# Block number loaded behind the one-hot tiles, and relative ids made one item ahead, in the sum stage of a two-layer graph network

## What was changed

The block number is loaded behind the one-hot tiles, directly ahead of the addition that uses it, where before it was loaded between rel and the tiles. Rel of item k+1 is made at the start of step k, ahead of the one-hot tiles of item k. The wait that guards rel's buffer is now on VectorE's own tiles (s_hot_b), and the wait on TensorE (s_sum), which guards the tiles' buffer, stands ahead of the tiles.

```diff
--- before.py
+++ after.py
@@ -999,21 +999,29 @@
 
         @block.vector
         def _(dve):
+            def within(i, c):
+                k = i * SLOTS + c
+                s = c % SLOTS
+                dve.wait_ge(rec_in[s], after(i, c, 16))
+                at_least(dve, s_hot_b, k - DEPTH + 1)
+                at_least(dve, s_apart, k - DEPTH + 1)
+                nc.vector.tensor_scalar(rel[:, c % DEPTH, :], rec[:, s, :, RW - 1], g.b128[:, SRC, bass.ds(k, 1)], None, ALU.subtract).then_inc(s_rel, 1)
+
             def step(i, c):
                 k = i * SLOTS + c
-                u, v, s = c % DEPTH, (c - 2) % DEPTH, c % SLOTS
-                if item(i, c):
-                    dve.wait_ge(rec_in[s], after(i, c, 16))
-                    at_least(dve, s_sum, k - DEPTH + 1)
-                    at_least(dve, s_apart, k - DEPTH + 1)
-                    nc.vector.tensor_scalar(rel[:, u, :], rec[:, s, :, RW - 1], g.b128[:, SRC, bass.ds(k, 1)], None, ALU.subtract).then_inc(s_rel, 1)
-                b = bass.ds(dve.value_load(g.bt[0:1, SRC, bass.ds(k - 2, 1)], min_val=0, max_val=NB), 1) if item(i, c - 2) else None
+                u, v = c % DEPTH, (c - 2) % DEPTH
+                if isinstance(k, int) and k == 0:
+                    within(i, c)
+                if item(i, c + 1):
+                    within(i, c + 1)
                 if item(i, c):
                     dve.wait_ge(s_rel, k + 1)
+                    at_least(dve, s_sum, k - DEPTH + 1)
                     for j in range(EARLY, CH):
                         hot_j = nc.vector.tensor_scalar(hot[:, u, j, :], g.iota[:, 0:P], rel[:, u, j:j + 1], None, ALU.is_equal)
                     hot_j.then_inc(s_hot_b, 1)
-                if b is not None:
+                if item(i, c - 2):
+                    b = bass.ds(dve.value_load(g.bt[0:1, SRC, bass.ds(k - 2, 1)], min_val=0, max_val=NB), 1)
                     dve.wait_ge(s_sum, k - 1)
                     at_least(dve, s_acc, k - 2)
                     nc.vector.tensor_tensor(g.sums[:, b, :], g.sums[:, b, :], ps_a[v][:, 0:D].unsqueeze(1), ALU.add).then_inc(s_acc, 1)
```

## The program it belongs to

```python
x = _layernorm(x + _L0_gnn_ref(x, src, dst, W, a_left, a_right))   # attention layer
# second layer
msg = concatenate([x[col], edge_attr, edge_t], axis=1)
agg = segment_sum(msg, row, num_segments=n)
out = 0.5 * (agg @ Wm + bm) + (x @ Wr + br)
x = _layernorm(x + out)
```

## Where the time went without the edit

| | |
|---|---|
| time, median of 3 runs | 5243.22 us (5241.44 to 5249.79) |
| the profiled execution's own time | 5243.93 us |
| its span | 5242.1 us |
| VectorE (DVE) busy | 2914.3 us, 56% |
| ScalarE (ACT) busy | 2724.6 us, 52% |
| TensorE (PE) busy | 3464.8 us, 66% |
| from 4800 to 4900 us, in the sum stage: PE / DVE / ACT busy | 83.47 / 59.62 / 80.06 us |
| same stretch: granted TensorE clock, DMA share | 1.00, 0.69 |

### Profiler output for the unedited kernel

How to read it: one execution, slowest core, us unless ns; L and a number is a source line. 1 busy time by engine, 2 the same in 40 slices (tenths; PEclk the granted TensorE clock), 3 DMA queues, 4 the chain that set the end, 5 groups by cost and what they waited for, 6 DMA issues and landing times. The chain is left out here.

```text
span 5242.1 us, 148618 instructions
## 1 busy us (share of the span) xinstructions
PE 3464.8 (66%) x31167; PEld 3070.3 (59%) x31168; DVE 2914.3 (56%) x14512; ACT 2724.6 (52%) x6664; POOL 3210.4 (61%) x3308
## 2 busy tenths in 40 slices
PE   1376666667667677666666666666666666688886
PEld 1266665656666566655566555555555565576765
DVE  6666666666666666675444444444444444455556
ACT  4255555555555555564333333333333333488887
POOL 0477777777777777724777777777777777400000
PEclk6567667676666766677777777878878777799998
DMA  3122222222222222213555555655555556476675
GB/s 93 29 56 54 54 55 54 54 54 55 54 54 55 54 55 55 54 20 81 133 135 133 134 133 132 134 133 132 134 132 135 134 132 136 118 194 190 191 190 161
DMA packets 766499, 535.56 MB, mean 102 GB/s; under 512 B 553853, under 2 KB 567108, under 8 KB 766144
## 3 DMA queue, kind: packets, MB, share of 16 engines
q1 hardware_dynamic: 661376, 316.99, 30.1%
q0 software_dynamic: 104896, 216.58, 14.4%
HBM read 419.96 MB, written 115.07 MB: 102 GB/s over the span
## 5 line engine op out<-in xcount | busy, mean ns | idle before, releaser
L814 POOL DMA_INDIRECT records<-rec,to x1639 | 1606.4, 980 | 520.4 <-issue 467.4
L433 POOL DMA_INDIRECT rows<-node_table,meta x1639 | 1577.8, 963 | 501.0 <-issue 472.9
L868 PE MATMUL ps_g<-wm,feat 128*128 128x128 f32 x3624 | 1039.9, 378 | 0.0
L829 ACT ACTIVATE apart<-dsts,nid 128x512 bf16<-128x512 int32 x453 | 326.9, 722 | 1257.0 <-DMA feat<-feat_h 1256.9
L516 PE MATMUL ps_o<-rows,wgt 128*128 128x130 f32 x3624 | 795.2, 387 | 71.9 <-DVE wgt L607 67.9
L884 DVE TENSOR_SCALAR rel<-meta,b 128x4 f32<-128x4 int32 x453 | 120.8, 267 | 1233.6 <-DMA feat<-feat_h 1233.5
L498 PE MATMUL ps_x<-identb,rows 128*128 128x128 bf16 x3624 | 401.9, 278 | 550.7 <-DMA rows<-node_table,meta 537.6
L867 PE MATMUL ps_g<-first,hot_t 128*128 x5436 | 759.5, 260 | 0.0
L868 PEld LDWEIGHTS ps_g<-wm,feat 128*128 128x128 f32 x3624 | 749.0, 256 | 0.0
L516 PEld LDWEIGHTS ps_o<-rows,wgt 128*128 128x128 f32 x3624 | 682.4, 280 | 87.7 <-DVE wgt L607 83.4
L498 PEld LDWEIGHTS ps_x<-identb,rows 128*128 128x128 bf16 x3624 | 304.9, 126 | 633.7 <-DMA rows<-node_table,meta 618.1
(11 more groups left out here) (178 smaller groups left out, 5867.1 us busy)
## 6 DMA issues: line engine op xcount, KB each, us to landing
rec<-records SPq DMA_DIRECT2D x453, 258.0 KB, 2.9
dsts<-dst_h SPq DMA_DIRECT2D x453, 256.0 KB
feat<-feat_h SPq DMA_DIRECT2D x453, 128.0 KB
rows<-node_table,meta POOLq DMA_INDIRECT x1639
records<-rec,to POOLq DMA_INDIRECT x1639
meta<-meta_h SPq DMA_DIRECT2D x907, 4.0 KB
node_table<-second SPq DMA_DIRECT2D x1, 3275.0 KB, 21.9
xt_sb<-xt SPq DMA_DIRECT2D x1, 3200.0 KB
```

The source lines that it names most:

```text
L433: pool.indirect_dma_start(out=rows[:, s, j, :], out_offset=None, in_=g.table_d, in_offset=bass.IndirectOffsetOnAxis(ap=meta[:, s, j, 0:1], ...
L814: pool.indirect_dma_start(out=g.rec_d, out_offset=bass.IndirectOffsetOnAxis(ap=to[:, s, j:j + 1], axis=0), in_=rec[:, s, j, :], in_offset= ...
L829: nc.scalar.activation(apart[:, :], dsts[:, c % SLOTS, :], ACT.Abs, bias=g.nid[:, bass.ds(k, 1)], scale=-1.0).then_inc(s_apart, 1)
L868: mm = nc.tensor.matmul(to_j, feat[:, s, j * P:(j + 1) * P], g.wm2[:, :], start=False, stop=True)
```

## On the chip

Change in run time: +0.62%.

| | before | after |
|---|---|---|
| median | 5242.33 us (4 runs, 5240.01 to 5249.79) | 5275.48 us (4 runs, 5273.64 to 5278.88) |
| span of the profiled execution | 5242.1 us | 5275.3 us |
| busy over the span, DVE / ACT / PE | 2914.3 / 2724.6 / 3464.8 us | 2964.0 / 2723.1 / 3480.2 us |

The change made the kernel slower by 33 us: the ratio is 1.0062, with a 95% interval of 1.0044 to 1.0079.

A forecast was written before the change was run, and what follows sets the result against it. The prediction took VectorE's 1.30 us item cycle to bound the sum stage. Its reordered steps came to 1.31 to 1.36 us, taken as 1.34: 0.04 more times 453 items, 18 us, giving 5261 us, range 5180 to 5300.

The forecast's parts named there:

- What bounds the stage: Sum stage: VectorE sets the pace at 1.30 us an item; ScalarE (1.11 us) and TensorE (1.16 us) have slack.
- Nothing says that it gets shorter there: the cycle is still all dispatches plus one load: VectorE's block-number load, moved between second tile and addition, is not removed and was not expected to shrink.
- the load as starting at the end of the operation ahead: On VectorE, the load would follow a 0.28 us tile, not 0.22 us rel; tile to addition 0.76, cycle 1.31 to 1.36 us.
- the 0.48 us of idle time ahead of the tiles: VectorE's idle between the end of rel and the tiles, taken to be the load of the block number.
- there is also one wait more: VectorE's item gets one more wait from the change; named without a size of its own.
- The 18 us of the forecast: Sum stage: VectorE's cycle taken as 1.34 us, 0.04 us more, times 453 items.
- the sign: Whole kernel: slower by over 0.2%, given a chance of 0.46.
- The waits of the addition and of rel now stand right behind the load, no longer under the two tiles: On VectorE after the second tile: these waits lose their cover; no separate size, addition to rel put at 0.20 us.
- Making rel an item ahead takes nothing off by itself: VectorE ahead of the tiles: the 0.48 us idle exceeds what a wait on rel needs, so no gain.
- The way to the other side: Load runs while VectorE's tiles execute: cycle falls 0.15 us to about 1.16, worth 68 us, 5175 us; faster by over 0.2%: 0.30.

## Review

### Why the prediction was right in direction and wrong in its reason

**Main cause.** The change adds one semaphore wait an item to VectorE, ahead of the one-hot tiles, and that wait costs about 0.07 us although it never has to wait. Over the 450 items that have it this is 32 us of the 33 measured. Two runs show it from both sides: the kernel before with only this wait added took 5271.54 us against 5239.97 (ratio 1.0063, 1.0046 to 1.0080), and the change in full with this one wait merged into another took 5240.09 us (ratio 1.0000, 0.9991 to 1.0010). In both the count of recorded instructions moved by exactly 450, one for each item from the fourth on. The tile's instruction, which had one wait, got a second one, and each second wait showed up as an instruction of its own, a semaphore record in VectorE's queue: the kernel before has 5414 of them and 5864 with the wait added; the change has 5827 and 5377 with the wait merged. The Trainium skill, page "Perfetto Trace Analysis", section "Identifying Dependency Chains", says that an instruction that waits on multiple engines may have EventSemaphore instructions inserted ahead of it with the additional conditions; the counts here agree.

**What bounds the stage: right.** The prediction put VectorE's own cycle of 1.30 us in charge, with ScalarE and TensorE in slack. Merging one wait on VectorE gave back the whole loss, so the cycle is VectorE's. But the engine isn't limited by its arithmetic. Its limit is its instruction queue: in the trace of the kernel before, the steps from one queue record to the next (waits, register work, the load and its check) add up to 1.30 us an item, all of the cycle, and the operations run beside them. The slack was smaller than the busy times say: SyncE, which starts the record transfers and doesn't occur in the prediction, still needed 1.23 us an item in the median (1.28 us in the mean) when VectorE's load was left out.

**"Nothing says that it gets shorter there: the cycle is still all dispatches plus one load": right, and stronger than was said.** With rel an item ahead and the second wait in place, the load ahead of the tiles took 5272.14 us and between them 5273.78 us; the change, with the load behind them, took 5275.48 us in its own comparison, at the same ratio (1.0061, 1.0063, 1.0062). The idle time follows the load (0.55, 0.44, 0.45 us in the items read), and the time stays.

**The step that failed: the load as starting at the end of the operation ahead, so that a tile of 0.28 us in place of rel of 0.22 us lengthens the cycle.** The rows of the kernel after seemed to bear it out (0.93 us from first tile to addition). But with the load put back behind rel, of 0.23 us, the kernel stayed just as slow (5272.14 us); the term is worth nothing. The trace shows why: the load doesn't wait for the operation ahead. It starts together with rel in the kernel before, and beneath the first tile in the kernel after. For the same reason the 0.48 us of idle time ahead of the tiles wasn't the load, as the prediction had it: the load takes 0.30 us and lies mostly under rel, and the gap is for the most part its register work of 0.19 us, its check and the steps between them. What should have been priced is the sentence beside it, "there is also one wait more", which got no number and so stood at nothing in the sum; it measured 0.07 us an item, 32 us in all. The 18 us of the forecast were a little over half of the measured 33 us, and they came from the wrong term. So the sign was right in part by luck: the prediction gave it a chance of 0.46, and the term that did decide it was named without a price.

**"The waits of the addition and of rel now stand right behind the load, no longer under the two tiles": no cost either.** They do show, as 0.25 us from addition to rel where there were 0.19 us. But with the load between the tiles, so that a tile stands ahead of those waits, the cycle was still 1.37 us; and with one wait less, addition to rel was 0.26 us and the cycle all the same 1.30 us. In a serial sum a satisfied wait costs the same wherever it stands; what moves is the gap in which it shows.

**"Making rel an item ahead takes nothing off by itself": right only while the load stands between rel and the tiles.** There the load and its register work cover the wait for rel. With the load moved behind the tiles and rel left in its own item, rel to tile took 0.26 us, where it takes 0.13 with rel ahead and as many waits, and the kernel took 5285.67 us against 5240.09 for the same load with rel ahead (two comparisons whose kernels before differ by 1 us). So the two parts of the change belong together: the load's move alone costs 47 us, rel ahead gives that back, and both together with no wait more gain nothing.

**The way to the other side, the load running under the tiles with 68 us to gain: it did run under them, and gained nothing.** In the trace of the kernel after, the load of 0.30 us starts while the first tile executes and ends before the second one does. But before the change it already ran beside rel, and what it holds up is the queue, not the arithmetic. With the load and its register work left out, the additions all going to one block, the kernel took 5193.51 us, 0.86% under the kernel before. None of the orders tried reached any of that. And even then the stage stopped at SyncE's start of the record transfers, one every 1.28 us in the mean, before TensorE's 1.16 us an item, so 5175 us was out of reach. The range from 5180 us left this rival's own 5175 us out.

A wait's record takes 0.02 us, and yet it moves the records behind it by 0.07 us. Where the rest goes isn't shown; the runs and traces show the price, and that it adds to the load's.

### What to carry to other kernels

If an engine has four operations of under 0.3 us in a cycle of 1.30 us, count what it issues, not what it computes: waits, register work and loads into registers add up one after the other. Moving one of them moves the gap and not the time, as long as it doesn't uncover a wait that really has to wait: the load moved behind the tiles with rel left in its own item cost 47 us. The profiler's records of the instruction queue, where a view gives them, show this sum directly. When a buffer's guard is changed in a reordering, count the waits of the loop before and after, and let one wait on a later event guard two buffers where it can; here that was the whole difference between 5275 and 5240 us. And read a gap's place as where a serial sum becomes visible, until a run that moves it back has shown that it is a cause.

### What the runs showed of the hardware

- A wait that was always satisfied cost VectorE about 0.07 us an item where its issue set the pace (cycle 1.30 to 1.37 us, and 31.6 us over the whole kernel). The Trainium skill, page "VectorE: DVE Perf Modes", section "The DRAIN you can't avoid", tells of eight copies with a semaphore after each that took as long as with one semaphore after the last, and that the semaphore costs nothing extra there. Here it did cost: the four operations of this cycle are 0.2 to 0.3 us long and leave the engine idle for 0.43 to 0.48 us of 1.30, while its queue records follow each other without a gap. That longer operations would hide the wait isn't shown here.
- A load of one word from SBUF into a register took VectorE's queue 0.30 us. It started beside the operation ahead (with rel at 4907.5 us before, under the first tile at 4907.6 us after), and did not wait for its end. With the register work (0.19 us) and the check behind it, it left 0.41 to 0.55 us without a VectorE operation in the items read, wherever it stood.
- SyncE started the record transfers (258 KB each) 1.23 us apart in the median once VectorE no longer held it up, with a register load in each turn; the stage then moved 206 GB/s, against 191 before.
